# Tokenizer of a fused transformer block: patch sums and side work moved between engines, transfers reordered

### What does this kernel compute?

```python
# tokenizer (s = 4, so a patch has n = 16 pixels; 8 heads of d = 8)
x = features.reshape(b, c, h, s, w, s)
reduce_feats = x.mean((3, 5)).reshape(b, c, hw).transpose(0, 2, 1)
unf = x.transpose(0, 1, 2, 4, 3, 5).reshape(b, c, hw, n).transpose(0, 2, 3, 1)
q = _ln(reduce_feats, ln_q_w, ln_q_b) @ Wq.T
kv = _ln(unf, ln_kv_w, ln_kv_b) @ Wkv.T
attn = softmax(einsum('bhpd,bhpnd->bhpn', q * scale, k), axis=-1)
aggre = einsum('bhpn,bhpnd->bhpd', attn, v).transpose(0, 2, 1, 3).reshape(b, hw, c)
return reduce_feats + aggre @ proj_w.T + proj_b
# whole block
h = concatenate([tokenizer(x), txt], axis=1)
h = h + differential_attention(_layernorm(h))   # then mixture, gate loop, mixture
```

### What was edited?

On TensorE, sixteen accumulating products with the identity sum the second pair's pixels into patches (5 before and 11 after the first pair's query projection), and products of zeros run while the first transfers are awaited. GpSimd loses those sums and gets a part of the sums over value products, with its deviations in four pieces and the weight fold moved ahead of the attention norm. ScalarE squares the second pair's pixels after the patch sums, copies the queries in two halves, and VectorE does the second pair's query norm during the first pair's scores and softmax. The keys of the second pair start before the output projection of the first. Banks in PSUM are reassigned. The spread has 6 larger stores in place of 12 and all the second and third parts are stored before they are loaded; the attention stage takes its first maxima ahead of its small constants. `pv[0]` becomes two buffers.

```diff
+    def store(part, side):
+
+        sp.wait_ge(made[part], 2 * side + 2)
+        sp.dma_start(scratch[part, side].rearrange("c p n -> p c n"), parts[:, 2 * side:2 * side + 2, part]).then_inc(stored[part, side], 16)
+
+    def load(part, side):
+
+        sp.wait_ge(stored[part, side], 16)
+        for g, of in enumerate((Q_PARTS, K_PARTS)[side]):
+            if of == part:
+                sp.dma_start((qe, ke)[side][g:96:6, :, :].rearrange("d (c m) n -> d c (m n)", c=2),
+                             scratch[part, side].rearrange("c (d m) n -> d c (m n)", m=8)).then_inc(done, 16)
+
+    store(0, 0)
+    store(0, 1)
+    load(0, 0)
+    load(0, 1)
+    store(1, 0)
+    store(1, 1)
+    store(2, 0)
+    store(2, 1)
+    load(1, 0)
+    load(1, 1)
+    load(2, 0)
+    load(2, 1)
...
+                sp.dma_start(xb[1][:, :], x[1]).then_inc(s["x_next"], 16)
                 weights(TOK_COLS, SEL_COLS, "w_sel")
-                sp.dma_start(xb[1][:, :], x[1]).then_inc(s["x_next"], 16)
...
+                def spread_deviations(m):
                     pl.wait_ge(s["vae"], m + 1)
-                    pl.tensor_tensor(rr[:, :, :, :].rearrange("p a b c -> p (a b c)"), va[:, :, :, :].rearrange("p a b c -> p (a b c)"),
-                                     half[:, 0:64], ALU.pow).then_inc(s["rr"], 1)
-
...
+                    for j in range(4):
+                        pl.tensor_tensor(rr[:, j].rearrange("p b c -> p (b c)"), va[:, j].rearrange("p b c -> p (b c)"),
+                                         half[:, 0:16], ALU.pow).then_inc(s["rr"], 1)
+
+                def patch_sum(n, pair):
+
+                    done = ON_POOL.index((n, pair))
+                    rows = pv[0][pair % 2][:, :].rearrange("p (a s m) -> p a s m", s=4, m=64)
+                    row = rows[:, :, 0].rearrange("p a (w t) -> p a w t", t=4)
+                    pl.wait_ge(s["b_used"], CH * n + 2 * pair + 1)
+                    pl.tensor_tensor(rows[:, :, 0:2], rows[:, :, 0:2], rows[:, :, 2:4], ALU.add).then_inc(s["pool_sum1"], 1)
+                    pl.wait_ge(s["pool_sum1"], done + 1)
+                    pl.tensor_tensor(rows[:, :, 0], rows[:, :, 0], rows[:, :, 1], ALU.add).then_inc(s["pool_sum2"], 1)
+                    pl.wait_ge(s["pool_sum2"], done + 1)
+                    pl.tensor_tensor(row[:, :, :, 0:2], row[:, :, :, 0:2], row[:, :, :, 2:4], ALU.add).then_inc(s["pool_sum3"], 1)
+                    pl.wait_ge(s["pool_sum3"], done + 1)
+                    pl.tensor_tensor(agg[:, 32 * pair:32 * pair + 32].rearrange("p (a w) -> p a w", w=16), row[:, :, :, 0], row[:, :, :, 1],
+                                     ALU.add).then_inc(s["pool_agg"], 1)
...
-                deviations(0)
-                patch_sums()
-                deviations(1)
+
+                def lowest(c):
+                    pl.wait_ge(s["e_mid"], c + 1)
+                    pl.tensor_tensor(front["parts"][:, c, 2, :], rest[c][:, 0:L], front["parts"][:, c, 1, :],
+                                     ALU.subtract).then_inc(s["e_lo"], 1)
+
+                deviation(0)
+                spread_deviations(0)
+                deviation(1)
+                for pair in POOL_PAIRS[0]:
+                    patch_sum(0, pair)
+                spread_deviations(1)
+                fold_weights()
                 attention_front()
-                fold_weights()
+                for c in range(3):
+                    lowest(c)
+                patch_sum(1, 0)
+                lowest(3)
+                for pair in POOL_PAIRS[1][1:]:
+                    patch_sum(1, pair)
...
+                def zero_products(count):
+
+                    for _ in range(count):
+                        pe.matmul(sps[:, :], zeros[:, 0:128], zeros[:, 0:512], start=True, stop=True)
+
+                pe.wait_ge(s["zeros"], 1)
+                zero_products(12)
...
+                def next_patches(first, last):
+
+                    if first == 0:
+                        pe.wait_ge(s["x_next"], 16)
+                        pe.wait_ge(s["stT"], 1)
+                    pixels = xb[1][:, :].rearrange("p (a s w t) -> p a s w t", s=4, w=16, t=4)
+                    for at in range(first, last):
+                        mm = pe.matmul(stats_ps[:, 0:256].rearrange("p (a w) -> p a w", w=16), W("ident"), pixels[:, :, at // 4, :, at % 4],
+                                       start=(at == 0), stop=(at == 15))
+                    if last == 16:
+                        mm.then_inc(s["next_ps"], 1)
...
+                def back_deviations(n):
+                    pe.wait_ge(s["c0"], n + 1)
+                    for j in range(4):
+                        pe.wait_ge(s["rrep"], 4 * n + j + 1)
+                        mm = pe.transpose(misc[:, 128 * j:128 * j + 128], rrep[:, j].rearrange("p a b c -> p (a b c)"), W("ident"))
+                    mm.then_inc(s["rr_ps"], 1)
+
                 def scores(n):
                     for pair in range(HALF + 1):
-                        if pair < HALF and (n > 0 or pair > 1):
+                        if 1 < pair < HALF:
                             keys(n, pair)
+                            if n == 0 and pair == 2:
+                                next_patches_back()
+                        if pair == HALF:
+                            back_deviations(n)
...
                 stats(0)
-                patches(0)
+                patches()
+                keep_busy(6)
                 stats_back(0)
                 keys(0, 0)
                 keys(0, 1)
-                queries(0)
-                keep_busy(22)
+                next_patches(0, 5)
+                keep_busy(6)
+                transposed_queries(0)
+                projected_queries(0)
+                next_patches(5, 16)
+                keep_busy(0)
                 scores(0)
                 stats(1)
                 values(0, False)
-                queries(1)
+                keys(1, 0)
+                keys(1, 1)
                 output(0)
...
+                def products(m):
                     act.wait_ge(s["q_ps"], m + 1)
-                    act.mul(qx[:, :, :], each(ahead_ps[:, 0:256], 256, 4), 1 / 8).then_inc(s["qx"], 1)
+                    wait_for(act, s["tb"], HALF * m)
+                    for part in range(2):
+                        patches_of = lambda ap: ap.rearrange("p (g k) -> p g k", k=128)[:, :, 64 * part:64 * part + 64]
+                        act.mul(qx[:, :, :].rearrange("p (g k) t -> p g k t", k=128)[:, :, 64 * part:64 * part + 64],
+                                patches_of(ahead_ps[:, 0:256]).unsqueeze(3).broadcast_to([128, 2, 64, 4]), 1 / 8).then_inc(s["qx"], 1)
...
-                squares(0)
+                for q in range(PARTS):
+                    squares(0, q)
                 patches(0)
                 means(0)
                 queries(0)
-                squares(1)
+                products(0)
+                act.wait_ge(s["next_ps"], 1)
+                act.copy(rf[:, :], stats_ps[:, 0:256]).then_inc(s["next_rf"], 1)
+                squares(1, 0)
+                patches(1)
+                squares(1, 1)
+                squares(1, 2)
+                squares(1, 3)
                 ratios(0)
                 exponentials(0)
                 means(1)
-                act.wait_ge(s["r2"], 1)
                 values(0, 0)
-                patches(1)
-                for pair in range(1, HALF):
-                    values(0, pair)
+                values(0, 1)
                 queries(1)
+                values(0, 2)
+                products(1)
...
                 def scores(n, last):
-                    v.wait_ge(s["qx"], n + 1)
-                    v.tensor_scalar(t0[:, :], qx[:, :, 0:1].rearrange("p a b -> p (a b)"), kb[:, :], None, ALU.mult).then_inc(s["t0"], 1)
-                    if n > 0:
-                        output(n - 1)
                     for pair in range(HALF):
+                        v.wait_ge(s["qx"], 2 * n + pair // 2 + 1)
                         v.wait_ge(s["k_ps"], HALF * n + pair + 1)
                         wait_for(v, s["s_ps"], HALF * n + pair - 1)
                         for side, c in enumerate(chunks(pair)):
                             tt = v.tensor_tensor(strips(tb[pair % 2][side][:, :]), strips((kv_ps, bps)[pair % 2][side][:, :]),
                                                  over_rows(qx[:, 32 * c:32 * c + 32, :], 2), ALU.mult)
                         tt.then_inc(s["tb"], 1)
+                        if pair == 0:
+                            v.wait_ge(s["qx"], 2 * n + 2)
+                            v.tensor_scalar(t0[:, :], qx[:, :, 0:1].rearrange("p a b -> p (a b)"), kb[:, :], None, ALU.mult).then_inc(s["t0"], 1)
+                            if n > 0:
+                                output(n - 1)
+                                centred_values(1)
+                        if pair == 2 and not last:
+                            queries(n + 1, 0)
+                        if pair == 3 and not last:
```

(150 more changed lines are left out.)

81 lines of the change are left out of this document (33 added, 48 removed).

### Where does the old version spend its time?

How to read it: one execution, slowest core, us unless ns; L and a number is a source line. 1 busy time by engine, 2 the same in 40 slices (tenths; PEclk the granted TensorE clock), 3 DMA queues, 4 the chain that set the end, 5 groups by cost and what they waited for, 6 DMA issues and landing times. The chain is left out here.

```text
span 418.4 us, 7664 instructions; the slowest of 8 cores (415.5 to 418.4 us)
## 1 busy us (share of the span) xinstructions
PE 362.2 (87%) x2679; PEld 214.3 (51%) x2679; DVE 283.6 (68%) x659; ACT 236.1 (56%) x626; POOL 179.3 (43%) x189
## 2 busy tenths in 40 slices
PE   1887878887889999999999978999699779989994
PEld 1251342256667666666766756766556323533432
DVE  1656897885799878988797988925565454456332
ACT  1452321723798979898798967743113553356350
POOL 1098092430573457897787655982021100010000
PEclk9999999998999999999999989999688999999998
DMA  7992300560056015501450000000000006000700
GB/s 169 349 344 82 118 0 2 153 177 11 12 158 173 2 57 156 131 2 55 145 143 0 4 1 2 1 2 2 0 2 1 0 4 150 2 0 17 156 2 20
DMA packets 12971, 29.33 MB, mean 70 GB/s; under 512 B 3556, under 2 KB 9732, under 8 KB 12420
## 3 DMA queue, kind: packets, MB, share of 16 engines
q1 hardware_dynamic: 12932, 28.83, 24.3%
HBM read 23.66 MB, written 5.16 MB: 69 GB/s over the span
## 5 line engine op out<-in xcount | busy, mean ns | idle before, releaser
L1141 ACT ACTIVATE a_e<-a_s,a_nmx 128x384 f32<-128x384 f32 x192 | 110.1, 592 | 6.2 <-DVE a_nmx L1242 5.5
L1242 DVE TENSOR_REDUCE a_nmx<-a_s 128x1 f32<-128x384 f32 x192 | 96.2, 550 | 9.7 <-PE a_s L965 9.3
L975 PE MATMUL a_t<-w,a_e 128*128 128x128 f32 x576 | 79.1, 274 | 0.3 <-POOL a_e L894 0.2
L894 POOL TENSOR_SCALAR a_e<-a_e,a_ratio 128x384 f32<-128x384 f32 x96 | 55.0, 592 | 45.7 <-DVE a_ratio L1252 45.3
L975 PEld LDWEIGHTS a_t<-w,a_e 128*128 128x128 f32 x576 | 67.6, 141 | 5.7 <-issue 1.1
L1882 ACT ACTIVATE k_gl<-k_l 128x768 f32<-128x768 f32 x36 | 29.0, 811 | 30.0 <-PE k_l L1806 30.0
L1141 ACT ACTIVATION_READ_ACCUMULATOR a_e<-a_s,a_nmx 128x1 f32 x192 | 41.4, 216 | 0.0
L1806 PE MATMUL k_l<-k_hTr,w 64*128 64x384 f32 x144 | 32.7, 533 | 2.5 <-ACT k_gl L1882 1.5
L965 PE MATMUL a_s<-a_ke,a_qe 96*128 96x384 bf16 x96 | 27.2, 334 | 6.8 <-ACT a_e L1141 6.6
L965 PE MATMUL a_s<-n_ke,n_qe 96*128 96x384 bf16 x96 | 26.7, 334 | 6.0 <-ACT a_e L1141 3.1
L1815 PE MATMUL k_a<-k_gl,w 128*64 128x384 f32 x144 | 30.7, 510 | 0.0
(11 more groups left out here) (379 smaller groups left out, 660.6 us busy)
## 6 DMA issues: line engine op xcount, KB each, us to landing
w<-pack_dram SPq DMA_DIRECT2D x1, 3478.0 KB, 28.9
n_scratch<-n_parts SPq DMA_DIRECT2D x12, 288.0 KB, 2.3
k_wb<-k_gates SPq DMA_DIRECT2D x8, 384.0 KB, 6.8
n_qe<-n_scratch SPq DMA_DIRECT2D x12, 192.0 KB, 3.5
n_ke<-n_scratch SPq DMA_DIRECT2D x12, 192.0 KB, 4.0
a_qe<-n_scratch SPq DMA_DIRECT2D x12, 192.0 KB, 3.9
a_ke<-n_scratch SPq DMA_DIRECT2D x12, 192.0 KB, 4.0
x_r<-x_dram SPq DMA_DIRECT2D x4, 512.0 KB, 9.9
```

Of the source, the lines that this page charges most:

```text
L894: pl.tensor_scalar(second, second, ratio[k][:, u:u + 1], 1.0, ALU.mult, ALU.mult).then_inc(s["scaled"], 1)
L975: mm = pe.matmul(t_ps[at % 2][:, 128 * j:128 * j + 128], E[at % RING][:, m, 128 * j:128 * j + 128], W("ident"), start=(m == 0), stop=(m == ...
L1141: act.activation(E[at % RING][:, m, :], s_ps[u % 2][:, m, 0:L], ACT.Exp, bias=nmx[:, u % 4, m:m + 1], accum_out=z[n % 2][:, u, m:m + 1]).t ...
L1242: v.tensor_reduce(nmx[:, u % 4, m:m + 1], s_ps[u % 2][:, m, 0:L], AX_X, ALU.max, negate=True).then_inc(s["mx"], 1)
```

### How long did it take before?

| what | before |
|---|---|
| median of 3 runs | 421.44 us (421.05 to 421.83) |
| the profiled execution itself | 420.23 us |
| its span, slowest core | 418.4 us (cores 415.5 to 418.4) |
| busy: TensorE, VectorE, ScalarE, GpSimd | 87%, 68%, 56%, 43% |
| GpSimd, the pair's 64 deviations a partition, one instruction | 10556 ns, 2 times |
| spread to DRAM, 12 stores, and back, 12 + 12 loads (both attention forms) | 2.3, 3.5 and 4.0 us to landing |
| tokenizer, start to the first attention score product | 97.87 us |

### Faster or slower?

The edit cost 1.4% of the run time.

The changed kernel takes 428.46 us (median of 4 runs, 427.27 to 428.62) against 421.63 us (421.05 to 423.37, 4 runs): ratio 1.0143, 95% interval 1.0111 to 1.0175. It is slower by 6.8 us, where 7 us less was forecast; the forecast for the other side, 423 us, is passed as well.

A forecast was written before the change was run, and what follows sets the result against it. VectorE's chain through scores, softmax and values paces the first 98 us, then the spread's last transfer. Gains of 4.3 us at the second softmax, 1.5 behind it and 0.7 from maxima, about 7 of 421.44: 414.5 us, 410.5 to 418.5.

The forecast's parts named there:

- the other side: Strongest way to slower: stride-four pixels halve product speed, first scores 7 us late, GpSimd's small sums delay values; 423 us; slower 0.04.
- 0.43 us for a product of 256 columns: New patch sums on TensorE: price estimated as half of a 512-column product in two halves of 0.43 us.
- eleven products, 4.7 us: First pair, up to the softmax: the eleven patch-sum products behind the queries take 4.7 us, ScalarE's squares slip behind them.
- net 0, perhaps 0.5 lost: First pair up to the softmax: 2 us brought forward, given back by the new patch sums; perhaps 0.5 us lost.
- a warmer TensorE and split queries: First pair, up to the softmax: these bring VectorE's first products about 2 us forward.
- sized at 2.5 us: GpSimd's four deviation pieces, then the 5.45 us fold, precede the attention norm's deviation; second softmax waits, 2.5 us back.
- an addition of 1.93 us: Softmax addition: 1.93 us beside GpSimd's patch sums, 0.69 in second pair; without those sums, 1.3 us gained, query norm's pieces included.
- From the first softmax to the first pair's bias: Softmax addition without GpSimd's patch sums gains 1.3 us; first pair's values, with query norm, centring and two reductions moved, 4.1.
- The keys started before the output: The next scores need no output first (product at 62.57 after the bias at 60.36): 1.4 us gained.
- The second pair's values and the spread: Behind the second softmax: three fewer reductions and an earlier weighting give 1.5 us; spread, with fewer stores, keeps up.
- Earlier first maxima: Attention stage: first maxima one place earlier give 0.7 us.
- the wait for a transfer: End of the first 98 us: the first attention product waits for the spread's last transfer.

### Why was the prediction wrong: the price of a product and a fold that holds VectorE?

**The measured outcome has one main cause and a second nearly as large.** The kernel became 6.8 us slower (428.5 against 421.6) where 7 us less were forecast. The change makes the tokenizer's sixteen identity products on TensorE read every fourth f32 pixel, and those take 14.9 us (4.78 + 10.13). With neighbouring pixels and all else equal they take 7.3 us (2.42 + 4.91), at the same granted clock of 1.00, and the kernel 420.8 us in place of 428.5. The second cause is the weight fold on GpSimd, moved ahead of the attention norm's deviation: with 16 of its 2968 columns left the kernel takes 421.5 us. With both edits it takes 414.1 us, 0.9833 of the kernel before (0.979 to 0.9877); both leave work out, so this is a bound and not a usable kernel.

**The price of a product: the step that failed first.** The forecast took 0.43 us for a product of 256 columns, half of what one of 512 columns takes in the statistics, and measured was 0.92. The statistics read their columns in a row. The width was carried over and the step between elements was not. The term "eleven products, 4.7 us" was 10.1, "net 0, perhaps 0.5 lost" was 10.4 lost up to the first softmax (28.62 us behind TensorE's transposes of the first pair's patch sums, the patch transposes, against 18.21). The trace of before had no row of such a product; the strongest way to the other side named half speed and gave 7 us of delay, and to "slower" the forecast gave 0.04, though nothing in the rows spoke against it; up to the first softmax the step cost 7.6 us (28.62 against 21.06 with neighbouring pixels). It was a single unmeasured price with eleven products in front of every score, and deserved a large part of the chance.

At a step of two f32 elements the same group took 4.96 us, as at a step of one, 4.91. This is what the Trainium skill states in "SBUF — State Buffer", section "Door 1: The DMA port swizzle": SBUF has lines of 16 bytes, and an access pattern needs two hits in each line to read at full rate. By that rule a step of 16 bytes pays and one of 8 does not, and the three kernels agree. The same paragraph of the Trainium skill names 4 f32 as the reach of a free stride; a step of four elements was not free here, and the measurement decides. That the line is the mechanism, no run here shows.

**The position of the products: mis-sized as well.** Even at 0.22 us a record the first softmax came 21.06 us behind the patch transposes, 2.85 later than before. TensorE works in order, so the eleven products stand between the query projection and the first scores, which started 13.0 us behind the transposes and not 10.2; ScalarE squares the second pair only after them and so copies the score offsets at 34.88 us, where before it did at 30.88, and then the deviations for which TensorE's last products ahead of the softmax wait. No run moved the products, so this share is read from the timelines alone. The forecast had set a warmer TensorE and split queries against this, to bring VectorE's first key products 2 us forward; at 0.22 us a record they came 9.0 us behind the patch transposes, and before the change 8.9. TensorE was warm (a statistics product 0.60 us and not 1.07), but over the eight cores the transposes came at 16.3 us in the mean and 16.4 before: the last quarter of the image arrived too late for it to matter.

**The fold: seen, but sized at 2.5 us where it cost 6 to 7.** The forecast had the fold delay the deviation behind it in GpSimd's queue. With 16 columns left the kernel is 6.9 us faster, 1.5% by the ratios. The fold's cost up to the second softmax was 3.91 us (13.35 against 9.44 with 16 columns), and another 3.34 behind it (2.3 in the mean over the cores): TensorE stood idle for 4.76 us, its granted clock fell to 0.50, the lower level of 1.2 GHz, and the attention's projections started 1.28 us apart and not 0.65. The forecast left the clock out; what the clock alone costs was not isolated. The queue is real, as the deviation could start only at 76.20, when the fold had ended, and by these rows it alone would have held the second softmax about as long. But taking the fold out of the queue does not free VectorE: with the fold one place behind the deviation, VectorE's next instruction on SBUF operands took 5.59 us (0.36 elsewhere) and the kernel 430.7; with the fold as GpSimd's last work the bias that ends the value sums took 4.63 us (0.35 elsewhere) and the kernel 427.0. What such an instruction meets is the fold itself. The Trainium skill says in "SBUF — State Buffer", section "SBUF: two separate sides", that VectorE and GpSimd share a pair of ports as an exclusive lock: a VectorE instruction in a 2-port mode or with two SBUF inputs and a GpSimd instruction keep each other out, and whoever starts first has the pair for the whole instruction. For the fold the traces agree: each held instruction ended with it, within 0.25 us. For GpSimd's power of -0.5, also between SBUF operands, they do not: beside it the first pair's bias, the same instruction, took 0.35 us (at 64.12, in a power that runs from 59.18 to 70.69) and the query norm's product 0.42 (at 22.30). There the measurement decides, and why the power holds nothing stays open.

The trace of before had a sign of the lock, an addition of 1.93 us beside GpSimd's patch sums and 0.69 without them, and the forecast used it only as a gain from taking the sums away. It began at 36.32 us and ended at 38.25, 0.54 behind the end of this patch sum:

```profile
35.81 1.90 POOL L253 TENSOR_TENSOR t_r<-t_vs 128x1024 f32<-128x1024 f32 x1
```

In the kernel before the fold ran beside the value sums, whose VectorE products read PSUM and whose reductions read one operand (1.29 and 1.27 us a pair, with or without it), and cost nothing that its rows show.

**What was right.** From the first softmax to the first pair's bias the change saves 6.35 us (24.77 to 18.42; in the mean over the cores 7.2) where 5.4 were forecast, and all kernels with the change show 18.4. The keys started before the output, without the fold's delay, save 2.09 us (11.53 to 9.44) where 1.4 were forecast. The second pair's values and the spread save 1.8 us (25.98 to 24.18) where 1.5 were. Earlier first maxima gave nothing to the total: from the first attention score to the end it is 320.5 us with and without, where 0.7 less was forecast. The forecast's terms add up to 6.5 us and were rounded to 7. Its 414.5 us is what the change yields with the two causes taken out, 414.1, by luck in part: the products' position cost 2.85 us that the forecast put at 0 to 0.5, and other terms gained more than was counted.

**The spread, the attention parts' way through DRAM, is not what bounds the stage after the change.** The forecast read the end from the wait for a transfer. On the slowest core of the changed kernel and of all its variants the first attention score came 2.00 to 2.03 us behind the last of the filler transposes that follow the output, also where the last load had been issued 12 us earlier. Before, it came 2.50 us behind the filler's end (95.37), so there a transfer may have ended last, by about half a microsecond.

### What carries over to other kernels?

A price taken from another row holds only if the step between elements is the same, not just engine, type and width: measure the strided read by itself before sixteen of them go in front of a chain. A long GpSimd sum or difference between SBUF operands belongs beside VectorE work that reads PSUM or reduces one operand; its place in its own queue and what VectorE does meanwhile both count, and taking care of the first alone gained nothing here. To a new wait on TensorE belongs what the products behind it cost at the lower clock: here up to 3.3 us behind an idle stretch of 4.76.

### What did the runs show of the hardware that was not expected?

- An f32 product of 256 columns on TensorE, two records: 0.22 us a record at a step of one or two elements, 0.46 at a step of four, at a granted clock of 1.00.
- While GpSimd's subtraction of 5.45 us runs, VectorE's instructions whose operands are all in SBUF wait for its end even at three elements a partition (0.17 us became 4.08), and so do a bias and a two-operand product; a reduction from SBUF (0.34 us) and products with a PSUM operand (1.29 us a pair) run on untouched.
- While GpSimd's power of -0.5 between SBUF operands runs, VectorE's instructions between SBUF operands are not held: the bias took 0.35 us beside it and 4.63 beside the subtraction.
- GpSimd's power of -0.5 on 64 elements a partition, 10.56 us in one instruction, is 11.5 us in four.
